# Attention: a head's maxima are turned one chunk later, in a bank between two of the next head's pieces

**Profiler page.** How to read it: one execution, slowest core, us unless ns; L and a number is a source line. 1 busy time by engine, 2 the same in 40 slices (tenths; PEclk the granted TensorE clock), 3 DMA queues, 4 the chain that set the end, 5 groups by cost and what they waited for, 6 DMA issues and landing times. The chain is left out here.

```text
span 1271.2 us, 19742 instructions
## 1 busy us (share of the span) xinstructions
PE 1033.7 (81%) x5066; PEld 748.0 (59%) x5067; DVE 642.8 (51%) x1261; ACT 500.3 (39%) x934; POOL 534.8 (42%) x453
## 2 busy tenths in 40 slices
PE   6999779999999999899128959999999999996000
PEld 5777545555555555487117848877778778885000
DVE  3333375666656665077683414344444444444687
ACT  2121005454445454522302415556555555452111
POOL 4000103324333422441147784566575584432774
PEclk9999859999999998999558979999999999999555
DMA  8333472666656664440719876676675677433786
GB/s 316 117 115 116 149 182 77 170 165 169 171 155 170 180 175 128 114 150 1 277 35 375 311 304 221 210 262 249 244 255 206 241 262 256 157 111 113 232 297 221
DMA packets 105765, 243.36 MB, mean 191 GB/s; under 512 B 23792, under 2 KB 24048, under 8 KB 101488
## 3 DMA queue, kind: packets, MB, share of 16 engines
q1 hardware_dynamic: 89856, 157.29, 39.4%
q0 software_dynamic: 15856, 85.47, 19.1%
HBM read 140.59 MB, written 97.65 MB: 187 GB/s over the span
## 5 line engine op out<-in xcount | busy, mean ns | idle before, releaser
L1162 POOL TENSOR_TENSOR expert_w_lo<-w_raw,expert_w_hi 128x3072 fp32r<-128x3072 f32 x31 | 211.4, 6818 | 158.6 <-ACT expert_w_hi L1238 158.5
L566 DVE TENSOR_REDUCE mx<-ps_s 128x1 f32<-128x512 f32 (+3 forms) x384 | 197.2, 552 | 117.4 <-PE ps_s L589 90.1
L523 ACT ACTIVATE probs<-ps_st 128x512 f32<-128x512 f32 (+1 forms) x320 | 156.6, 551 | 178.8 <-PE ps_st L609 178.7
L464 POOL TENSOR_SCALAR_AFFINE_SELECT probs<-probs 128x256 f32<-128x256 f32 x128 | 51.0, 406 | 259.6 <-ACT probs L523 258.0
L105 PE MATMUL ps_gu<-expert_w_hi,xT_hi 128*128 (+1 forms) x384 | 153.1, 399 | 6.2 <-POOL expert_w_lo L1162 2.2
L589 PE MATMUL ps_s<-ks,qs 96*128 96x512 f32 (+3 forms) x384 | 143.4, 398 | 16.2 <-DVE mx L558 15.1
L1315 DVE TENSOR_SCALAR gu<-ps_gu 128x512 f32<-128x512 f32 x96 | 66.4, 691 | 175.8 <-PE ps_gu L105 175.8
L105 PE MATMUL ps_gu<-expert_w_hi,xT_lo 128*128 (+1 forms) x384 | 151.5, 395 | 0.0
L105 PE MATMUL ps_gu<-expert_w_lo,xT_hi 128*128 (+1 forms) x384 | 150.7, 392 | 0.0
L630 PE MATMUL ps_o<-probs,vs 128*64 128x512 f32 (+3 forms) x768 | 148.2, 508 | 0.0
L609 PE MATMUL ps_st<-qs,ks 97*128 97x512 f32 (+3 forms) x384 | 137.6, 396 | 1.3 <-ACT probs L523 1.3
(11 more groups left out here) (189 smaller groups left out, 1869.4 us busy)
## 6 DMA issues: line engine op xcount, KB each, us to landing
w_raw<-in_weights_dram POOLq DMA_DIRECT2D x30, 1536.0 KB, 7.0
xs<-zeros SPq DMA_DIRECT2D x32, 784.0 KB
xt<-xs SPq DMA_DIRECT2D x98, 256.0 KB, 2.8
ys<-y SPq DMA_DIRECT2D x96, 256.0 KB, 2.2
qs<-q_hi SPq DMA_DIRECT2D x64, 128.0 KB, 3.2
ks<-k_hi SPq DMA_DIRECT2D x64, 128.0 KB, 3.5
w_raw<-in_weights_dram SPq DMA_DIRECT2D x3, 1536.0 KB, 16.8
ys<-zeros_e POOLq DMA_DIRECT2D x9, 512.0 KB, 7.4
```

Source lines behind the costliest of these rows:

```text
L464: pool.affine_select(out=at, in_=at, compare_op=ALU.is_ge, fill=0.0, base=0, pattern=[[0, 2], [1, P]], channel_multiplier=-1).then_inc(mas ...
L523: act.activation(probs[x][k % 3][:, lo:lo + n], ps_st[u % 3][:, 0:n], ACT.Exp).then_inc(exp_done, 1)
L566: dve.tensor_reduce(out, ps_s[n % 3][:, 0:w], AX.X, ALU.max).then_inc(s_taken, 1)
L1162: pool.tensor_tensor(w_lo[:, slot[q]], w_raw[q % RAW][:], f32(w_hi[:, slot[q]]), ALU.subtract).then_inc(w_low, 1)
```

**Timings so far.**

- time, median of 3 runs: 1269.33 us (1268.83 to 1272.3)
- profiled execution: 1272.81 us, span 1271.2 us
- PE busy: 1033.7 us (81%)
- DVE busy: 642.8 us (51%)
- ACT busy: 500.3 us (39%)
- PE busy between 280 and 320 us: 37.61 of 40 us, granted clock 1.00
- L566 reductions of the pieces, DVE: 197.2 us in 384
- L597 turns, PE: 32, first at 172.7, last at 510.5 us

**Computes.**

```python
qkv = x @ w_qkv                       # x: [2, 1024, 512]
q, k, v = split(qkv)                  # 16 heads of 32, 2 sequences
scores = einsum('bqhd,bkhd->bhqk', q / sqrt(32), k)
scores = where(causal_mask, scores, -1e10)
attn = softmax(scores, axis=-1)
out = einsum('bhqk,bkhd->bqhd', attn, v).reshape(b, s, 512) @ w_out
```

**Patch.** Head i's turn moves from the first chunk after its last piece to the chunk behind that. By then bank 2 is in use by the next head's pieces, so the turn takes the place just ahead of the piece with number TURNED_IN[i] (the sixth piece of the next head in the loop), in that piece's bank, which is bank 2 again; the turn waits until the bank's last piece was reduced, and the piece waits for ScalarE's copy. Within the chunk this is the second piece, where before it was the third. ScalarE's copy moves to the same chunk, still after the chunk's first exponential. The first two heads' turns stay as they were. SyncE's program is not changed.

```diff
-        LEAD = 9
-        GROUPS = 3 * NH
+        FIRST = 3 * NP_
         LAST = NC_ * NP2
+        STARTS = [FIRST + 4 * c for c in range(LAST + 3)]
+        TURNS = [[(c + 5) // 3] if c % 3 == 1 and (c + 5) // 3 < NH else [] for c in range(LAST + 2)]
+
+        TURNED_IN = {0: NP_ + 2, 1: 2 * NP_ + 2}
+        for c in range(LAST + 2):
+            for i in TURNS[c]:
+                TURNED_IN[i] = STARTS[c] + (2 if STARTS[c] % NP_ == 0 else 1)
+        ROW_OF = {number: i for i, number in TURNED_IN.items()}
...
-                act.activation(neg_row[i % 4][:, :], ps_s[2][0:KB, 0:P], ACT.Copy, scale=-1.0).then_inc(row_done, 1)
+                act.activation(neg_row[i % 4][:, :], ps_s[TURNED_IN[i] % 3][0:KB, 0:P], ACT.Copy, scale=-1.0).then_inc(row_done, 1)
...
                 exp(c, 0, 0)
-                if grp % 3 == 0 and grp <= GROUPS:
-                    row(grp // 3 - 1)
+                for i in TURNS[c]:
+                    row(i)
                 exp(c, 0, 1)
...
-                if n == 2 and i > 0:
-                    pe.wait_ge(row_done, i)
-                elif NP_ * i + n > 2:
-                    pe.wait_ge(s_taken, NP_ * i + n - 2)
+                if number in ROW_OF:
+                    pe.wait_ge(row_done, ROW_OF[number] + 1)
+                elif number > 2:
+                    pe.wait_ge(s_taken, number - 2)
...
             def turn(i):
+                at = TURNED_IN[i]
                 pe.wait_ge(max_done, i + 1)
-                pe.transpose(ps_s[2][0:KB, 0:P], mx[i % 2][:, :], ident[:]).then_inc(turned, 1)
+                if at % NP_ != 2:
+                    pe.wait_ge(s_taken, min(at - 2, NP_ * NH))
+                pe.transpose(ps_s[at % 3][0:KB, 0:P], mx[i % 2][:, :], ident[:]).then_inc(turned, 1)
...
             for c in range(LAST + 2):
-                grp = LEAD + c
-                ahead, turning = grp < GROUPS, grp % 3 == 0 and grp <= GROUPS
                 if c >= 2:
                     values(c - 2, 0)
                     values(c - 2, 1)
-                if turning:
-                    turn(grp // 3 - 1)
+                for i in TURNS[c]:
+                    turn(i)
                 banks = [(part, x) for part in range(len(PARTS[c % NC_])) for x in range(2)] if c < LAST else []
-                for j in range(4):
+                ahead = list(range(min(STARTS[c], NP_ * NH), min(STARTS[c + 1], NP_ * NH)))
+                for j in range(max(4, len(ahead))):
                     if j < len(banks):
                         scores_T(c, *banks[j])
-                    if ahead:
-                        piece(grp, j)
+                    if j < len(ahead):
+                        piece(ahead[j])
```

More of the change, by code:

```diff
@@ L534, in _ @@
             for c in range(LAST):
-                m, k, grp = c // NC_, c % NC_, LEAD + c
+                m, k = c // NC_, c % NC_
                 exp(c, 0, 0)
-                if grp % 3 == 0 and grp <= GROUPS:
-                    row(grp // 3 - 1)
+                for i in TURNS[c]:
+                    row(i)
                 exp(c, 0, 1)
@@ L577, in _, with piece @@
         def _(pe):
-            def piece(grp, j):
-                i, n = grp // 3, 4 * (grp % 3) + j
+            def piece(number):
+                i, n = number // NP_, number % NP_
                 t, k0, w, diag = PIECES[ORDER[i % 2][n]]
@@ L636, in _ @@
             pe.wait_ge(setup, SETUP)
-            for grp in range(LEAD):
-                if grp % 3 == 0 and grp > 0:
-                    turn(grp // 3 - 1)
-                for j in range(4):
-                    piece(grp, j)
+            for n in range(FIRST):
+                if n in (NP_, 2 * NP_):
+                    turn(n // NP_ - 1)
+                piece(n)
             for c in range(LAST + 2):
-                grp = LEAD + c
-                ahead, turning = grp < GROUPS, grp % 3 == 0 and grp <= GROUPS
                 if c >= 2:
```

**Outcome.** Slower: a run takes 1.1% more time than it did.

The changed kernel takes 1285.38 us (median of 4 runs, 1283.91 to 1288.04) against 1270.82 us of the kernel before in the same series: ratio 1.011, 95% interval 1.0089 to 1.0132, so about 14.5 us slower. The forecast was 1273 us, 3 to 4 us slower.

What follows compares the result with a forecast made beforehand. TensorE was taken as almost full (37.61 of 40 us), so its few gaps count. Terms: 10 - 6 + 4 = +8 us; with half of the 10 taken, about +3 to +4: 1273 us, range 1260 to 1285.

Steps and rivals of the forecast that it cites:

- The gain: Attention loop, turns of heads' maxima: TensorE's 14 waits for VectorE's last maximum vanish, at most 12.5 us gained, some 13 with refill.
- the refill: TensorE's refill behind each removed wait at a turn, raising the gain from 12.5 us to some 13 us.
- The second instead of the third slot: Piece needing the bank after the turn has less work before it while awaiting ScalarE's copy: 0.25 us x 31, about 7 lost.
- The queue: SyncE: odd head's row holds loads, store and next gather some 3 us; 1.3 x 8, about 10 us lost.
- the 8 pairs whose gather was late: Head pairs where VectorE already waited for a gather, 11.3 us in all; their new round estimated at 23.4 us.
- The other pairs: Pairs outside those 8: about 6 us gained and 4 us lost to the wait for the row's copy.
- half of the queue's 10 us: Reduction of SyncE's queue loss because gathers vary, giving about +3 to +4 us instead of +8.
- the +8 of the full sum: Whole kernel if the queue costs all its 10 us: 10 - 6 + 4 = +8 us.
- The way to the other side: SyncE's queue makes up the 3 us in landing waits; 13 us gained less 7: about 1263 us; chance of faster 0.36.

**Why the forecast had the direction and missed the size.**

The main cause of the outcome is SyncE's queue, which issues in program order. The change makes the odd head's maxima one chunk later, and the DMA of that head's row stands in the queue ahead of twelve loads, a store and the next gather of the denominators. With one head's loads put ahead of that row the kernel took 1271.38 us, 14.0 us less than the changed kernel's 1285.38 and level with the kernel before (1270.88 us in that series). With the turn as before and only that row held back in the queue, the kernel before took 1311.6 us. So relieving the queue takes the whole loss away, and holding the row is enough for a loss.

The measured kernels, taken in one order:

| step | us |
|---|---|
| kernel before, to the changed kernel with the queue relieved and the turn in the third slot (1261.73) | -9.1 |
| from there, the piece behind the turn stands second in its chunk, not third (1271.38) | +9.6 |
| from there, the loads stand behind the row again, which holds the queue (1285.38) | +14.0 |
| sum | +14.5 |

The steps add up because each is a difference of two measured kernels, and their sizes depend on the order: with the queue still held, the third slot made the changed kernel 8.8 us slower (1294.18 us). The first row holds the gain of the turns and, with it, whatever the moved loads would give the kernel before, which was not run: VectorE waited 11.3 us for gathers before the change and not at all with the queue relieved, so the 14.0 us can hold more than the row's hold.

- **The gain, forecast at 12.5 us at most, about 13 with the refill.** The waits did vanish. What reached the time was 9.1 us in the kernel with both costs taken away, with the moved loads in it. Right in kind; how much of the 9.1 us is the turns' is not shown.
- **The second instead of the third slot, forecast at 7 us.** It cost 9.6 us with the queue relieved. TensorE's matmuls were idle for the copy 10.9 us in 28 waits, 0.39 each; before the change only weight loads waited for it, 6.3 us. Right in kind, somewhat too small.
- **The queue, forecast as: the row holds it some 3 us, and the 8 pairs whose gather was late take a round of 23.4 us instead of 22.1.** The path was right. The hold itself was smaller than 3 us: 1.0 us on average ahead of that row in eleven rounds, at most 2.65. The round was forecast well: all eleven took 23.04 us on average instead of 22.15, and the seven of them that had a late gather before grew by 1.2 us each, forecast at 1.3. VectorE now waited for a gather 12 times instead of 8.
- **The other pairs, forecast to gain 2 us in all (6 gained at the turns, 4 lost to the row).** The other four of the eleven rounds grew by 1.7 us in all, and the round ahead of the eleven, where the queue stood 3.72 us for the odd row, by 2.6 us.
- **The step that failed most: half of the queue's 10 us was taken off "since gathers vary", and so +8 became +3 to +4 us.** The forecast had no row for this half. The measured change, +14.5 us, was about four times +3 to +4, and the +8 of the full sum would have been nearer. The measured 1285.38 us lies 0.4 us beyond the upper end of the range of 1260 to 1285 us, in a series in which the kernel before took 1270.82 us, 1.5 us more than when the forecast was made. So the direction came by the path that was forecast, and the 1273 us did not.
- **The way to the other side, that the queue makes up the hold in its landing waits.** It didn't. From the odd head's row to the next even head's row, which spans the loads, the store and the landing waits, the queue took 12.25 us on average over the eleven rounds, and 12.26 us before the change.

On the queue the Trainium skill, "DMA: Bandwidth & Descriptors", section "Issuing engines are not separate DMA queues", says that DMAs from several engines run on the same 16 DMA engines, and that starting them from more than one engine saves only the sequencer's time, which is usually small relative to the DMA itself. For one load the changed kernel's trace agrees: about 0.42 us to issue, against a median of 3.2 to 3.4 us from issue to landing. Twelve loads in a row, though, hold SyncE from 321.59 to 327.42 us, 5.8 us of a round of 24, and where they stand relative to a wait is what moved the gather.

**What to carry to other kernels.**

Before work is made later, look up which in-order queue waits for its result, and what stands behind that wait: here a row that no matmul waited for between 185 and 520 us held back a gather that VectorE did wait for. Fill the gap with the queue's work that waits for nothing, as one head's loads did here. And a turn borrowed from a ring of banks delays the piece that needs that bank next, so put it where the most work stands between the turn and that piece, but only once the rest of the loop can use the time: with the queue relieved the third slot took 9.6 us off, with the queue held it added 8.8 us.

**What was not expected of the hardware.**

A kernel got slower although the wait that the edit was aimed at went away. With the turn in the third piece's bank and the queue still held, TensorE's idle time for the copy vanished, yet the time rose from 1285.38 to 1294.18 us. In its trace a matmul at 268.84 us comes after 1.48 us of waiting for VectorE, TensorE is busy 0.96 of the 2 us from 268 to 270 us, and more than 6 us at a granted clock of 0.50 follow. The mean granted clock between 200 and 500 us is 0.94 against 0.99. In the kernel before with only the row held back it is 0.93 against 0.98, beside turns that waited up to 3.6 us. How much of either loss is the clock's was worked out as an estimate, 15 us each, and not tried. The changed kernel itself, at 0.99 against 0.98 before, lost nothing to the clock in that stretch: its loss is idle time, 19.5 of the 300 us without a matmul against 12.5 before.

The Trainium skill, "TensorE: Matmul & The Clock Gate", section "What's actually happening", says that a clock gate lets the array run at the full or at the lower rate according to how busy TensorE has just been. By that rule stalls can cost twice, once as idle time and once as slower matmuls after them; the traces of those two runs agree, with 0.50 from 270 to 276 us in the first.
